# Graph network kernel: the accumulating transfers of a quad issued ahead of the gathers of the quad fifteen later

### What does this kernel compute?

```python
hi = h[ei]
hj = h[ej]
x = jnp.concatenate((hi, hj, d2), axis=-1)
msg = jax.nn.silu(x @ mW1 + mb1)
msg = _layer_norm(msg, ln_g, ln_b)
msg = jax.nn.silu(msg @ mW2 + mb2)
agg = jax.ops.segment_sum(msg, ei, num_segments=h.shape[0])
y = jnp.concatenate((h, agg), axis=-1)
y = jax.nn.silu(y @ uW1 + ub1) @ uW2 + ub2
return h + y
```

### Which lines change?

In the loop of GpSimd's program for this stage the call that issues the gathers of quad q+15 moves behind the one that issues the accumulates of quad q-2. No instruction is added or removed, and no wait is changed in itself.

```diff
--- before.py
+++ after.py
@@ -610,12 +610,12 @@
                         compute_op=ALU.add).then_inc(e[0][f"added{u}"], 16)
 
             for q in range(-LAG - 1, TILE_QUADS + 2):
-                if q + LAG + 1 < TILE_QUADS:
-                    gather_0(q + LAG + 1)
                 if q == 2:
                     pool.wait_ge(s_tables, 16 * TABLES)
                 if q >= 2:
                     add(q - 2, q % 2)
+                if q + LAG + 1 < TILE_QUADS:
+                    gather_0(q + LAG + 1)
 
             pool.wait_ge(s_xrows, STORES)
```

### What did one profiled run look like?

One profiled execution on the slowest core, in us unless ns is written; L12 is line 12 of the kernel. 1 busy time (PEld: TensorE's weight loads), 2 busy tenths in 40 slices (PEclk: granted clock), 3 DMA queues, 4 the chain that ended last, 5 costly groups with the idle time before them and its releaser, 6 DMA issues. The chain is left out here.

```text
span 4478.5 us, 77768 instructions
## 1 busy us (share of the span) xinstructions
PE 3279.0 (73%) x15999; PEld 2386.6 (53%) x16000; DVE 2704.9 (60%) x12039; ACT 1489.2 (33%) x2782; POOL 3004.6 (67%) x2621
## 2 busy tenths in 40 slices
PE   7557777777777777777777778887466666666676
PEld 3246666666566656666666666675233333333345
DVE  6356666666666666666766667777344444444457
ACT  2224444444444444444444445633000000000005
POOL 0258888888888888888888887612666666666643
PEclk9768888888889888889998889998677777777788
DMA  4655555555555555555555555755333333333323
GB/s 147 206 157 93 93 94 93 93 94 93 92 93 93 93 92 93 94 92 93 94 93 93 92 94 83 132 159 157 90 90 89 90 90 90 89 89 89 90 63 114
DMA packets 336087, 455.23 MB, mean 102 GB/s; under 512 B 53568, under 2 KB 282524, under 8 KB 335772
## 3 DMA queue, kind: packets, MB, share of 16 engines
q0 software_dynamic: 199680, 327.32, 39.8%
q1 hardware_dynamic: 116844, 105.48, 8.2%
q10 hardware_dynamic: 19248, 19.66, 1.3%
HBM read 296.41 MB, written 155.62 MB: 101 GB/s over the span
## 5 line engine op out<-in xcount | busy, mean ns | idle before, releaser
L607 POOL DMA_INDIRECT sum<-arena,sidx x832 | 1327.3, 1595 | 302.6 <-issue 251.3
L596 POOL DMA_INDIRECT arena<-p_tab,esrc x832 | 816.3, 981 | 462.9 <-issue 417.1
L637 POOL DMA_INDIRECT arena<-x_tab,esrc x832 | 794.0, 954 | 453.3 <-issue 191.3
L888 PE MATMUL ps<-arena 128*125 x1760 | 705.9, 491 | 460.1 <-DVE arena L1636 231.5
L791 PE MATMUL ps<-w,arena 128*128 128x256 f32 x3328 | 833.6, 383 | 3.9 <-ACT arena L1018 3.9
L888 PEld LDWEIGHTS ps<-arena 128*125 128x125 f32 x1760 | 391.6, 240 | 757.2 <-issue 696.8
L754 PE MATMUL ps<-arena 128*128 128x256 f32 x1664 | 569.1, 502 | 286.7 <-ACT arena L1008 285.2
L1636 DVE TENSOR_TENSOR arena<-ps,arena 125x257 f32 x880 | 374.5, 426 | 651.8 <-remote 236.2
L791 PEld LDWEIGHTS ps<-w,arena 128*128 128x128 f32 x3328 | 567.4, 190 | 121.1 <-issue 4.7
L754 PEld LDWEIGHTS ps<-arena 128*128 128x128 f32 x1664 | 399.4, 252 | 388.6 <-issue 320.2
L1397 DVE TENSOR_TENSOR arena<-ps,arena 128x256 f32 x880 | 372.7, 424 | 377.7 <-issue 238.5
(11 more groups left out here) (186 smaller groups left out, 4001.5 us busy)
## 6 DMA issues: line engine op xcount, KB each, us to landing
arena<-loc_tab SPq DMA_DIRECT2D x220, 125.0 KB
arena<-sum SPq DMA_DIRECT2D x200, 128.0 KB, 2.2
sum<-scr ACTq DMA_DIRECT2D x3, 6400.0 KB
arena<-p_tab,esrc POOLq DMA_INDIRECT x832
sum<-arena,sidx POOLq DMA_INDIRECT x832
arena<-x_tab,esrc POOLq DMA_INDIRECT x832
sum<-scr SPq DMA_DIRECT2D x1, 6400.0 KB
arena<-x_tab SPq DMA_DIRECT2D x50, 128.0 KB, 2.0
```

The source lines that it names most:

```text
L596: pool.indirect_dma_start(out=ring0[:, tile % RING, :], out_offset=None, in_=p_tab[:, :], in_offset=bass.IndirectOffsetOnAxis(ap=esrc[:, t ...
L607: pool.indirect_dma_start(out=sums[u][:, :], in_=tot[:, par, u, :], in_offset=None, out_offset=bass.IndirectOffsetOnAxis(ap=sidx[:, par, u ...
L637: pool.indirect_dma_start(out=ring[:, tile % LATER_RING, 0:D], out_offset=None, in_=x1_tab[:, :], in_offset=bass.IndirectOffsetOnAxis(ap=e ...
L888: nc.tensor.matmul(ps[0:NB, u, 0:CW], same1[:, par, u, :], ring[:, bass.ds(at[u], 1), :].rearrange("p a c -> p (a c)"), start=True, stop=T ...
```

### How long did it take before?

| | |
|---|---|
| time, median of 3 runs | 4484.14 us (4475.21 to 4486.34) |
| the profiled execution: its time, its span | 4480.26 us, 4478.5 us |
| busy: PE, DVE, ACT, POOL | 3279.0, 2704.9, 1489.2, 3004.6 us |
| accumulates of this stage on POOL (L607) | 832, 1327.3 us busy |
| gathers of this stage on POOL (L596) | 832, 816.3 us busy |

### Faster or slower?

Slower: a run takes 8.2% more time than it did.

The changed kernel takes 4848.38 us, median of 8 runs, against 4477.97 us of the kernel before beside it: ratio 1.0822, 95% interval 1.0810 to 1.0834, so 8.2% or 370 us slower. The profiled execution has a span of 4845.5 us.

A forecast was written before the change was run, and what follows sets the result against it. The prediction took a two-step loop as the bound: 20.8 plus GpSimd's 12.7 is 33.5 us, 16.8 a step against 12.7; 4.1 us more over some 195 steps, about 790 us, gives 5270 us, 8 in 10 within 4960 to 5600.

The forecast's parts named there:

- GpSimd bounds the stage before: Gather and accumulate stage, kernel before: GpSimd's four gathers and four accumulates take 12.7 us a step, with hardly a wait.
- The next gathers behind a quad's accumulates are one quad nearer: GpSimd's list: gathers of quad n+17, no longer n+18, follow quad n's accumulates; the loop spans two steps, not three.
- The length of the loop's part outside GpSimd: From last gather issued through VectorE, transposes and sums to the end of ScalarE's evacuation: 20.8 us.
- Last gather to first add: Loop link from the last gather issued on GpSimd to VectorE's first add of that quad: 3.8 us.
- VectorE's step: Loop link on VectorE, from its first add to the end of the normalising: 10.9 us.
- The sums: Loop link on TensorE, the sums of a quad between transposes and ScalarE's evacuation: 3.75 us.
- the forecast of 16.8 us: The loop's 33.5 us (20.8 plus GpSimd's 12.7) over two steps: 16.8 us a step, becoming the bound.
- the terms may shrink: Loop terms may be shorter, from idle time in VectorE's row and less GpSimd competition: 15.4 us a step gives 5000 us.
- less competition from GpSimd: GpSimd, now idle at times, competes less, one of two reasons the loop's terms may shrink; no separate size given.

### Why the kernel got slower, and why by half of what was forecast

**Main cause.** GpSimd's accumulates of a quad now stand between ScalarE's evacuation of that quad and the next gathers, and this closes a dependency loop over two steps: gathers issued, landed, VectorE's step, TensorE's transposes and sums, ScalarE's evacuation, four accumulates, next gathers. In one round read from the changed kernel's trace the loop takes 28.55 us, 14.3 us a step, where GpSimd's own eight issues need 12.8. The mean step went from 12.80 to 14.68 us, and 1.88 us times the 191 steps in which both calls issue is 359 of the measured 370 us. Three runs show that it is this loop. With one of the four accumulates ahead of the gathers and three behind, the time was 4459 us against 4453 before; with three ahead 4673 us, a step 0.89 us shorter than with four, where half of an accumulate with its issue is 0.94; and with the evacuation lengthened by 1.06 us the changed kernel took 106 us more, one half of it a step, while the kernel before, with the same lengthening, kept its pace.

**GpSimd bounds the stage before: right.** Issue after issue with 0.30 us between them, 12.80 us a step in the mean.

**The next gathers behind a quad's accumulates are one quad nearer, so the loop goes over two steps instead of three: right**, and the forecast of a slower kernel with it. The prediction gave 5270 us in a range from 4960 to 5600; 4848 lies below that range.

**The length of the loop's part outside GpSimd, 20.8 us from the last gather to the end of the evacuation: wrong; it is 15.9** in the round read (2004.68 to 2020.61), and 16.7 in the mean of quads 40 to 184 of the changed kernel's trace. This is the step that failed. The sum took each link from a step of the kernel before, in which GpSimd set the pace and the links had time to spare. Three of them were too long:

- Last gather to first add: taken as 3.8 us, measured 2.1 after. In the kernel before VectorE was still normalising the quad before until 2006.86, and the add began at 2006.88: the row showed when VectorE came free, not when the gather landed. In the changed kernel the add is released by the gather itself.

- VectorE's step: taken as 10.9 us, measured 9.6. The step of the kernel before held a wait for ScalarE's first activation (1.04 us in the step that the prediction read), which had vanished after. Over the stretch from 800 to 2600 us of each trace, first the wait in the kernel before (in total, times, longest), then the group of these instructions in the one after, whose idle time is the last number:

```profile
DVE bst L1406 <- ACT arena L980: 94.6, 64, 3.5
```
```profile
L1406 DVE BATCH_NORM_STATS2 bst<-arena 128x6 f32<-128x256 f32 x492 | 184.2, 417 | 0.0
```

- The sums: taken as 3.75 us, measured 1.89. The row was one of the longest of its stage: the pages give 569.1 us for the sums of the 208 quads before, 2.74 us a quad, and 438.4 us after, 2.11 a quad. First the page's group before, then after:

```profile
L754 PE MATMUL ps<-arena 128*128 128x256 f32 x1664 | 569.1, 502 | 286.7 <-ACT arena L1008 285.2
```
```profile
L754 PE MATMUL ps<-arena 128*128 128x256 f32 x1664 | 438.4, 411 | 3.7 <-ACT arena L1008 2.4
```

In the step that the prediction read TensorE had waited 1.93 us just before the sums, and ran them at the lower of its two levels. The first row is the stretch of the sums before, the second after; behind start, end and length stand the busy times of PE, PEld, DVE, ACT and POOL, then the granted clock, the DMA share and GB/s:

```profile
2009.90:2013.80 3.90, 3.86 (x10) 2.93 (x11) 3.16 (x18) 2.27 (x4) 2.98 (x4) 0.50 0.58 89
```
```profile
2017.40:2019.30 1.90, 1.90 (x10) 1.34 (x8) 0.00 (x0) 1.73 (x3) 1.42 (x2) 1.00 0.28 78
```

The granted clock is 0.50, 1.2 GHz, in the first and 1.00, 2.4 GHz, in the second, for the same eight matmuls of L754. In this round of the changed kernel the transposes and the sums follow TensorE's long multiplication without a pause of more than 1 us, and the sums met the full clock. It is not so in every step: in the step before, TensorE waited 2.33 us, and the transposes then took 1.97 us and the sums 2.69. Nor was the clock of the stage higher after, 0.87 against 0.90 before. The Trainium skill, "TensorE: Matmul & The Clock Gate", Part 1, tells of just these two levels, the lower one after idling; the granted clocks of the two rows are these levels. The wait ahead does not settle the level by itself: one step earlier in the kernel before, the same eight matmuls took 1.97 us, at a granted clock of 1.00, after a wait of 1.27 us:

```profile
1997.09 1.97 PE L754 MATMUL ps<-arena 128*128 128x256 f32 x8 [1.27 <-ACT arena L1008]
```

Together 1.6 + 1.3 + 1.9 = 4.8 us of a loop over two steps, 2.4 us a step: the forecast of 16.8 us becomes 14.4, near the 14.3 of the round read. With the mean of 16.7 us in place of 20.8 it becomes 14.7, the measured mean step. The prediction had named this direction ("the terms may shrink", down to 15.4) and not gone far enough. Of its two reasons the idle time in VectorE's row was one; the other, less competition from GpSimd, gave little: an add of VectorE took 424 ns before and 425 after, a normalising write 434 and 420.

**The gathers' transfer time was not the cause.** VectorE's largest wait after is for gathers, 936 us. It is where the loop is seen, not its cause: the add that waits for a quad's gathers began about 2 us after the last of them had left GpSimd, in the changed kernel (2.17 us in the mean of quads 40 to 184) and, with one accumulate ahead, in the run that lost nothing (2.12 us in the mean; in the rows here the last gather ended at 2002.73, which is 2001.78 and 0.95, and the add began at 2004.80):

```profile
2001.78 0.95 POOL L596 DMA_INDIRECT arena<-p_tab,esrc  x1 [0.30 <-issue]
...
2004.80 0.42 DVE L1399 TENSOR_TENSOR arena<-ps,arena 128x256 f32 x1 [2.88 <-DMA arena<-p_tab,esrc]
```

The Trainium skill, "Perfetto Trace Analysis", section "DMA Instruction — SWDGE (GPSIMD)", says that the end shown for such an instruction is when its descriptors are made, not when the data has moved. The 2.1 us between the last gather's end and the add that waited for it agree.

### What carries over to other kernels?

In a software pipeline across engines, swapping two calls in one engine's list can leave each engine's work the same and still take one step away from a loop that passes through it: write down, for each transfer, what it follows in its own list and how many steps later the data it feeds comes back, and divide the loop's latency by that number. Compare the result with the busiest engine's step; the larger set the pace in this kernel. By the links of the round read, summed, the loop gives 11.6, 13.4 and 14.4 us a step with one, three and four accumulates ahead of the gathers; measured were 12.81 (GpSimd's own pace), 13.79 and 14.68, and the kernel lost 0.1%, 5% and 8%. Take the links of a loop from rows where the wait was ended by the link itself; rows of a kernel with slack in the loop can show when the next engine came free, its waits and a lowered clock instead, and here made 20.8 us of 15.9. Take the mean of a link and not one row: a single step had 3.75 us for sums that took 2.74 in the mean.

### What was not expected of the hardware?

In the kernel before, ScalarE's comparison (L990) waited 756.9 us in 135 steps of the 1800 us, ended by nothing that the waits name, and in the steps read it began 3.5 to 6.2 us after the rows of the transposed keys (L744) that it needs; in the changed kernel it began right at their end. The two rows are from the waits (in total, times, longest), first before, then after:

```profile
ACT arena L990 <- remote: 756.9, 135, 7.4
```
```profile
ACT arena L990 <- PE ps L744: 378.8, 87, 7.0
```

The semaphore records of the traces tell what ended it: TensorE's own signal that the transposed keys are done. For quads 40 to 184 of the kernel before this signal came 4.6 us (median) after the end of L744's rows, and the comparison began at most 0.11 us behind it in the 143 quads whose signal is recorded; in the changed kernel it came 0.01 us after the rows' end (median of the 98 recorded). The ends of TensorE's rows are modelled, so the rows of L744 before cannot be read as the time when the keys were there. Why the signal is late in one kernel and not in the other stays open. In ScalarE's list the message activation stands behind this comparison and began late too, which lengthened links that the prediction read; that the changed kernel is slower does not hang on it.
